# The last four output tiles are interleaved with the first expert block

### What is the reference?

```python
x = L0_attn_x                                   # (2, 8192, 1024) f32
xn = _layernorm(x)
# attention, 16 heads of 64
q, k, v = (einsum('bsd,dhk->bshk', xn, W) + b for each of q, k, v)
attn = softmax(einsum('bqhk,bshk->bhqs', q, k) / 8)
ctx = einsum('bhqs,bshk->bqhk', attn, v)
y = xn + einsum('bqhk,hkd->bqd', ctx, Wo) + bo
a = (y - mean(y)) * rsqrt(var(y) + 1e-3) * gamma + beta
# 8 experts, the best 2 for each token, F = 2048
p, idx = top_k(softmax(xn @ gate_w), 2); p = p / sum(p)
h = silu(xn @ gate_up_w[e][:, :F]) * (xn @ gate_up_w[e][:, F:])
f = sum over the two e of p * (h @ down_w[e])
out = x + a + f
```

### Which lines change?

Tiles 12 to 15 get the same transposes and projections in halves, in the same two PSUM banks, as tiles 0 to 11, on a clock of 64 virtual steps that begins when attention ends. In each step come first some of the 64 units (four matmuls each) of the gate-up of expert block 0, 12 in the first and 52 over the others. ScalarE copies the transposed context of these tiles and normalises their input, as it did, in pieces. The weights' buffer is split: pieces 0 to 3 keep theirs, pieces 4 and 5 lie where attention has buffers, and are loaded for block 0 when its last step is done. The three first transposing loads of the expert input are issued among the tiles' loads in the last pair. For all 16 tiles the inverse root of the second norm is made by GpSimd (add, then power -0.5) in place of a logarithm and an exponential on ScalarE. The diff leaves out declarations, and deleted bodies where only the new ones stand.

```diff
@@ -108,7 +108,7 @@
 SIDE = [side_work(order) for order in ORDER]
 
 
-TE = TQ - 4
+NE = TQ - 4
 TAIL_AT, TAIL_WIN = 4, 15
 
 
@@ -128,7 +128,20 @@
 PE_TAIL = tail_events([(("tr", 0), 0), (("tr", 1), 2)] + [(("wo", i), 4 + i * 11 // 18) for i in range(18)])
 DVE_TAIL = tail_events([(("ev", 0), 1), (("ev", 1), 3), (("xn", 0), 5), (("y", 0), 9), (("y", 1), 15),
                         (("norm", 0), 19), (("out", 0), 25)])
-ACT_TAIL = tail_events([(("rstd", 0), 24)])
+ACT_TAIL = tail_events([(("ev", 0), 1), (("ev", 1), 3), (("xn", 0), 5)])
+FIRST_FILL, FILL_STEPS = 12, 64
+def fill_units(v):
+    def done(n):
+        return FIRST_FILL + n * (4 * 16 - FIRST_FILL) // FILL_STEPS if n else 0
+    return list(range(done(v), done(v + 1)))
+TAIL_END = max(PE_TAIL) + 1
 
 
 def bank_use():
...
@@ -289,7 +302,8 @@
-        ring = at("ring", NPIECE * 8 * D, BF16, 82240)
+        ringu = at("ringu", 4 * 8 * D, BF16, 82240)
+        ringd = at("ringd", 2 * 8 * D, BF16, 0)
@@ -441,29 +451,28 @@
             E.wait_ge(t_k, gen_a(NP * NCH - 1, 0) + 1)
             E.wait_ge(t_v, NP * NCH)
             E.wait_ge(v_sr, 1)
-            for t in range(TQ):
-                if t >= 2:
-                    if t - 2 < TE:
-                        E.wait_ge(v_xf, t - 1)
-                    else:
-                        E.wait_ge(a_xf, t - 1 - TE)
-                    E.wait_ge(g_xb, t - 1)
-                E.dma_start(out=xre[:, (t % 2) * D:(t % 2 + 1) * D],
-                            in_=d_x[t * 128:(t + 1) * 128, :]).then_inc(d_o[t % 2], 16)
-            for i in range(2):
-                E.wait_ge(d_sx[i], 16 * TQ)
-            E.wait_ge(t_pv, NSTEP)
-            E.wait_ge(v_ct, NP * NQB)
-            E.wait_ge(t_ca, 2 * TE)
             def load_block(b):
                 E.dma_start_transpose(
                     out=xtb[:, (b % 3) * DC * BT:(b % 3 + 1) * DC * BT].bitcast(U16).rearrange("p (c n) -> p c n", c=DC),
                     in_=d_xs[b * BT:(b + 1) * BT, 0:D]).then_inc(d_xb[b % 3], 16)
 
-            for b in range(NBK):
-                if b >= 3:
-                    E.wait_ge(t_gu, 4 * (b - 2))
+            for t in range(TQ):
+                if t >= 2:
+                    if t - 2 < NE:
+                        E.wait_ge(v_xf, t - 1)
+                    else:
+                        E.wait_ge(a_xf, t - 1 - NE)
+                    E.wait_ge(g_xb, t - 1)
+                E.dma_start(out=xre[:, (t % 2) * D:(t % 2 + 1) * D],
+                            in_=d_x[t * 128:(t + 1) * 128, :]).then_inc(d_o[t % 2], 16)
+                if t == 6:
+                    for i in range(2):
+                        E.wait_ge(d_sx[i], 16 * TQ)
+                    for b in range(3):
+                        E.wait_ge(t_ca, 2 * (b + 1))
+                        load_block(b)
+            for b in range(3, NBK):
+                E.wait_ge(t_gu, 4 * (b - 2))
                 load_block(b)
             for i in range(2):
                 E.wait_ge(d_yw[i], 16 * ((NBK + 1 - i) // 2))
...
@@ -608,14 +617,38 @@
                 E.tensor_tensor(out=outst[:, (t % 2) * D:(t % 2 + 1) * D], in0=xre[:, (t % 2) * D:(t % 2 + 1) * D],
                                 in1=betr[:], op=ALU.add).then_inc(g_xb, 1)
 
+            def second_rstd(t):
+                E.wait_ge(v_ag2, t + 1)
+                i = t % 2
+                E.tensor_tensor(out=vare[:, i:i + 1], in0=mv2[:, 2 * i + 1:2 * i + 2], in1=constv[:, 1:2],
+                                op=ALU.add).then_inc(g_ve, 1)
+                E.wait_ge(g_ve, t + 1)
+                E.tensor_tensor(out=rstd2[:, i:i + 1], in0=vare[:, i:i + 1], in1=constv[:, 2:3],
+                                op=ALU.pow).then_inc(g_rs2, 1)
             add_beta(0)
             add_beta(1)
+            second_rstd(0)
             for t in range(TQ):
                 E.wait_ge(v_out, t + 1)
                 E.dma_start(out=d_out[t * 128:(t + 1) * 128, :],
                             in_=outst[:, (t % 2) * D:(t % 2 + 1) * D]).then_inc(d_ow[t % 2], 16)
+                if t == NE - 2:
+                    E.wait_ge(t_pv, NSTEP)
+                    load_ring(0, 4)
+                    load_ring(0, 5)
+                if t + 1 < TQ:
+                    second_rstd(t + 1)
                 if t + 2 < TQ:
                     add_beta(t + 2)
+                if t == NE:
+                    load_ring(1, 0)
+                    load_ring(1, 1)
+                elif t == NE + 1:
+                    load_ring(1, 2)
+                elif t == NE + 2:
+                    load_ring(1, 3)
 
             last_token = E.to_reg(Q - 1)
 
@@ -633,21 +666,16 @@
             E.wait_ge(v_sr, 1)
             for i in range(2):
                 E.wait_ge(d_ow[i], 16 * TQ // 2)
-            E.wait_ge(a_xf, TQ - TE)
-            load_ring(0, 4)
-            load_ring(0, 5)
-            for b in range(NBK):
+            for b in range(1, NBK):
 
                 if b + 1 < NBK:
                     load_ring(b + 1, 0)
-                if b:
-                    load_ring(b, 4)
-                    load_ring(b, 5)
+                load_ring(b, 4)
+                load_ring(b, 5)
                 if b + 1 < NBK:
                     load_ring(b + 1, 1)
                     load_ring(b + 1, 2)
-                if b:
-                    add_block(b - 1)
+                add_block(b - 1)
                 if b + 1 < NBK:
                     load_ring(b + 1, 3)
             add_block(NBK - 1)
...
@@ -835,75 +866,58 @@
             times_v(NSTEP - 2)
             times_v(NSTEP - 1)
 
...
+            def gate_up(b, u, parts):
+                n = 4 * b + u
+                for k in parts:
+                    if k == 0:
+                        E.wait_ge(d_w[u], 16 * (b + 1))
+                        if u == 0:
+                            E.wait_ge(d_xb[b % 3], 16 * (b // 3 + 1))
+                        if n >= 2:
+                            E.wait_ge(a_sil, n - 1)
+                            E.wait_ge(v_hid, n - 1)
+                        else:
+                            E.wait_ge(a_exp, NSTEP - 1 + n)
+                    s, q, half = k // 8, k // 2 % 4, k % 2
+                    o = (n % 2) * 1024 + (q // 2) * 512 + (2 * s + q % 2) * BT
+                    for c in range(4 * half, 4 * half + 4):
+                        xo = (b % 3) * DC * BT + c * BT
+                        wo = (u * 8 + s * 4 + q) * D + c * 128
+                        mm = E.matmul(psA[:, o:o + BT], ringu[:, wo:wo + 128], xtb[:, xo:xo + BT],
+                                      start=(s == 0 and q % 2 == 0 and c == 0),
+                                      stop=(s == 1 and q % 2 == 1 and c == DC - 1))
+                    if k == 15:
+                        mm.then_inc(t_gu, 1)
+            for v in range(TAIL_END - NSTEP):
+                if v < FILL_STEPS:
+                    for k in fill_units(v):
+                        gate_up(0, k // 16, [k % 16])
+                for what, t in PE_TAIL.get(NSTEP + v, ()):
+                    early_tile(t, *what)
             for kind, b, u in expert_steps():
                 if kind == "gu":
...
+                    if b:
+                        gate_up(b, u, range(16))
                 else:
                     E.wait_ge(v_hid, 4 * (b + 1))
                     if b >= 2:
                         E.wait_ge(v_y0, b - 1)
                         E.wait_ge(a_y, b - 1)
                     elif b == 0:
...
+                        E.wait_ge(v_cx, NP * NQB)
+                    else:
+                        E.wait_ge(v_ya, 2 * TQ)
                     for j in range(2):
                         E.wait_ge(d_w[4 + j], 16 * (b + 1))
                         for f in range(8):
                             fc = 8 * j + f
                             ho = (b % 2) * FC * BT + fc * BT
                             for dh in range(2):
...
+                                wo = fc * D + dh * 512
+                                mm = E.matmul(acc[(b % 2) * 2 + dh], hidb[:, ho:ho + BT], ringd[:, wo:wo + 512],
                                               start=(fc == 0), stop=(fc == FC - 1))
                         mm.then_inc(t_dp, 1)
 
...
@@ -948,61 +962,50 @@
                     evacuate_tile(n - 1)
             evacuate_tile(NT - 1)
 
...
             for g in range(NSTEP):
...
                 E.wait_ge(t_s, g + 1)
                 E.activation(pt[:, (g % 4) * 1024:(g % 4 + 1) * 1024], psA[:, (g % 2) * 1024:(g % 2 + 1) * 1024],
                              AF.Exp, bias=EXP_BIAS, scale=0.125).then_inc(a_exp, 1)
 
...
+            def late_tile(t, what, half):
+                i = t % 2
+                if what == "ev":
+                    E.wait_ge(t_ca, 2 * t + half + 1)
+                    E.wait_ge(t_wa, 2 * (t - 1))
+                    E.activation(ctxt[:, i * D + half * 512:i * D + half * 512 + 512],
+                                 (psK if half == 0 else psV)[:], AF.Copy).then_inc(a_ca, 1)
+                else:
```

(129 more changed lines are left out.)

### What does the profiler show before the change?

One profiled execution on the slowest core, in us unless ns is written; L12 is line 12 of the kernel. 1 busy time (PEld: TensorE's weight loads), 2 busy tenths in 40 slices (PEclk: granted clock), 3 DMA queues, 4 the chain that ended last, 5 costly groups with the idle time before them and its releaser, 6 DMA issues.

```text
span 3103.7 us, 90922 instructions; the slowest of 8 cores (3040.7 to 3103.7 us)
## 1 busy us (share of the span) xinstructions
PE 2893.8 (93%) x38146; PEld 1817.1 (59%) x38146; DVE 619.2 (20%) x1077; ACT 2180.8 (70%) x2446; POOL 476.5 (15%) x529
## 2 busy tenths in 40 slices
PE   5689999999999999999999998999799999999998
PEld 3455555555555555555555554444577777877786
DVE  6721111111111111111111111255311111111111
ACT  6789999999999999999999999998111111111111
POOL 1000000001001000010000001011233333333332
PEclk9799999999999999999999999999899999999999
DMA  9973326657656667676575564112366466367620
GB/s 277 289 213 129 137 69 134 159 133 160 147 133 158 154 147 139 145 156 134 129 151 110 132 151 151 35 70 70 112 194 188 75 162 195 64 165 197 194 43 3
DMA packets 136392, 434.84 MB, mean 140 GB/s; under 512 B 77056, under 2 KB 77264, under 8 KB 103744
## 3 DMA queue, kind: packets, MB, share of 16 engines
q0 software_dynamic: 67888, 264.64, 37.4%
q1 hardware_dynamic: 68112, 164.38, 17.7%
HBM read 852.55 MB, written 169.66 MB: 329 GB/s over the span
## 4 chain that ended last, share of the span: by engine, by line
PE 76%; ACT 10%; DMA 7%; issue 4%; DVE 3%; SPq 0%; DVEq 0%; POOLq 0%; ACTq 0%; POOL 0%
PE psB L763 20%; PE psA L745 18%; PE psA L888 16%; ACT pt L964 9%; PE psK L667 6%; PE psV L675 6%; DMA ring<-wsc,widx 5%; PE psB L906 4%; DMA xst<-x 2%; PE psK L906 2%; PE psV L906 2%; PE psK L671 2%; ACT xnTs L934 1%; DVE cx L1261 0%; DVE stats L1016 0%
## 5 line engine op out<-in xcount | busy, mean ns | idle before, releaser
L964 ACT ACTIVATE pt<-psA 128x1024 bf16<-128x1024 f32 x2048 | 1904.3, 1047 | 55.7 <-PE psA L745 49.1
L763 PEld LDWEIGHTS psB<-vx,pt 128*128 128x128 bf16 x16384 | 614.3, 98 | 502.2 <-issue 502.0
L763 PE MATMUL psB<-vx,pt 128*128 128x65 bf16 x16384 | 862.4, 195 | 31.0 <-issue 14.8
L745 PE MATMUL psA<-qt,kt 64*128 64x512 bf16 x4096 | 802.8, 387 | 30.3 <-ACT pt L964 25.5
L888 PE MATMUL psA<-xtb,ring 128*128 128x128 bf16 x9984 | 588.6, 222 | 53.1 <-DMA ring<-wsc,widx 40.0
L888 PEld LDWEIGHTS psA<-xtb,ring 128*128 128x128 bf16 x9984 | 579.2, 100 | 68.7 <-issue 59.3
L1001 ACT ACTIVATE silb<-psA 128x512 f32<-128x512 f32 x156 | 93.1, 597 | 529.0 <-PE psA L888 524.4
L745 PEld LDWEIGHTS psA<-qt,kt 64*128 64x128 bf16 x4096 | 202.2, 92 | 430.8 <-issue 343.5
L667 PE MATMUL psK<-xnTs,wqkv 128*128 128x512 bf16 x1024 | 372.4, 397 | 13.5 <-DVE kt L1026 8.1
L675 PE MATMUL psV<-wqkv,xnTs 128*128 128x128 bf16 x4096 | 365.6, 219 | 0.1
L586 POOL DMA_INDIRECT ring<-wsc,widx x234 | 233.8, 999 | 577.6 <-PE psA L888 351.4
(11 more groups left out here) (185 smaller groups left out, 1141.5 us busy)
## 6 DMA issues: line engine op xcount, KB each, us to landing
xnTs<-xnT SPq DMA_DIRECT2D x91, 1024.0 KB
wsc<-gate_up POOLq DMA_DIRECT2D x64, 1024.0 KB, 9.6
xst<-x SPq DMA_DIRECT2D x64, 512.0 KB, 14.1
wsc<-down POOLq DMA_DIRECT2D x32, 1024.0 KB, 9.4
xnT<-xnTs SPq DMA_DIRECT2D x16, 1024.0 KB, 11.1
xs<-zero POOLq DMA_DIRECT2D x13, 792.0 KB, 4.6
xre<-x SPq DMA_DIRECT2D x16, 512.0 KB
out<-outst POOLq DMA_DIRECT2D x16, 512.0 KB, 3.1
```

The costliest lines, as they stand in the source:

```text
L745: mm = E.matmul(psA[:, o:o + 512], kt[p % 2][hh * 64:hh * 64 + 64, kc * 128:(kc + 1) * 128], qt_[p % 2][hh * 64:hh * 64 + 64, qb * 512:(qb ...
L763: mm = E.matmul(psB[:, hh * 512 + j * 65:hh * 512 + j * 65 + 65], pt[:, po:po + 128], vx[p % 2][:, vo:vo + 65], start=(kc == 0 and j == 0) ...
L964: E.activation(pt[:, (g % 4) * 1024:(g % 4 + 1) * 1024], psA[:, (g % 2) * 1024:(g % 2 + 1) * 1024], AF.Exp, bias=EXP_BIAS, scale=0.125).th ...
```

### What were the times without the change?

| | |
|---|---|
| time, median of three runs | 3088.16 us (3075.64 to 3091.96) |
| span of the profiled execution, slowest core | 3103.7 us |
| spans of the eight cores in it | 3040.7 to 3103.7 us |
| PE busy | 2893.8 us (93%) |
| ACT busy | 2180.8 us (70%) |
| DVE busy | 619.2 us (20%) |
| POOL busy | 476.5 us (15%) |
| DMA, mean | 140 GB/s |

### What happened to the run time?

Change in run time: -0.72%.

| | before | after |
|---|---|---|
| time, median of six runs | 3084.78 us (3074.21 to 3091.96) | 3060.68 us (3051.21 to 3115.41) |
| ratio to before | | 0.9928 [0.9906, 0.9951] |
| span of the profiled execution, slowest core | 3103.7 us | 3056.0 us |
| last head pair, the faster four cores | 247.6 to 248.1 us | 247.8 to 247.9 us |
| the stage (below), median of eight cores | 73.3 us | 50.1 us |

The ratio makes the kernel 0.72% faster, 22 us of 3085.

The account below looks back on a forecast made before the run. The prediction took waits, not TensorE, to bound the stretch after attention: 37 us, 3.6 us and 6.91 us make 48 in place of 73, 25 us less; with 3 us from the last head pair, 3061 us, range 3043 to 3078.

Parts of the forecast that it names:

- What bound the stage before: End of attention to first down projection, 73 us: last store (3.35 us), weight pieces queued after it, TensorE waiting for them.
- the down matmuls: Block 0's down projection on TensorE at the end of the stretch after attention, counted at 6.91 us.
- What was waited for before: After attention, TensorE was said to wait until 2216.94 us for the weight pieces queued after the last store.
- the quarter of block 1: A quarter of expert block 1's work on TensorE, counted at 3.6 us in the stretch after attention.
- The sum for the stage: End of attention to end of first down projection: 37 us, 3.6 us and 6.91 us, 48 us in place of 73.
- The gate-up matmuls and the four tiles: TensorE after attention: 14.4 us gate-up, 18.8 us tiles, about 2 us last context block, 2 us waits: 37 us.
- the waits: TensorE's waits left among the four tiles and the gate-up after attention, put at 2 us.
- VectorE's work fits beside it: After attention, VectorE's 33.6 us of work were to fit beside TensorE's 48 us.
- The root on GpSimd gains 3 us in the last pair: Last head pair: logarithm and exponential (0.29, 0.20 us) leave full ScalarE, 5 us for 11 tiles, 3 counted.
- The way to the other side: Ordered VectorE and GpSimd queues and moved transposes make interleaving follow the old ladder, exponentials lose time: 3095 us; slower 0.05.

### Why was the prediction right?

The prediction was 3061 us, the time is 3060.68 us. The direction holds, and the mechanism does; one term was wrong and one a little off. That the two times agree to 0.3 us is luck: 27 us were taken off a first median of 3088.16 us, where the measured gain is 22 us and the median of six runs before is 3084.78 us.

**What bound the stage before: right, and the main cause.** The prediction put the end of the stage on a queue: last store, then the load of the down pieces behind it, then the down matmuls. From the last exponential of attention to the end of the first down matmuls the kernel took 73.3 us before and 50.1 us after (medians of the eight cores), 23.2 us less. The time fell by 22 us (ratio 0.9928 [0.9906, 0.9951]) and the median of the eight cores by 20 us, so nearly all of it reached the end, as forecast. Its main cause is that the down pieces are loaded when attention ends and not behind the last store: with that load alone put back the stretch took 69.2 us, so 19.1 us of the 23.2 were gone, and TensorE waited 17.9 us in one piece for the weights. The interleaving is the second part: with it alone undone the stretch took 61.0 us, 10.9 us more. With both undone it took 74.3 us. The median of the eight cores ranks them alike: 3043.0 us after, 3050.0 us without the interleaving, 3058.0 us with the late load, 3064.2 us with both undone, 3062.8 us before. The time of the slowest core does not separate the two, with 3074 us for either. With the late load the interleaving buys little, as the end then hangs on the last store, and that one is issued later with it (46.4 us after attention's last exponential, 42.0 us with both undone).

**What was waited for before: right, one step later than told.** The wait that ended at 2216.94 us was for the first index load of block 1, which moves nothing but stood behind the two down pieces in GpSimd's queue. The quarter of block 1 came behind this wait:

```profile
2217.49 5.59 PE psA L888 x64
```

It took 5.59 us, at a mean granted clock of 0.64 from 2217.5 to 2223 us, and 3.57 us after. These 2 us are a part of the 73.3 us of before.

**The sum for the stage: 48 us forecast, 50.1 us measured.** The gate-up matmuls and the four tiles were put at 37 us with waits; they took 39 us, from 2149.10 to 2187.96 us on core 6. The term that was too small is the waits: 2 us were allowed for, and TensorE waited 3.8 us for ScalarE's copies of the transposed context, 0.5 us for the last exponential and 0.3 us for VectorE. 1.98 us of that is one wait, in which ScalarE loads a table and does the SiLU of the first gate-up part ahead of the copy. The down matmuls took the 6.91 us of before, and the quarter of block 1 took 3.57 us where 3.6 were counted. 32 down matmuls of 512 columns in 6.91 us are 0.216 us each. The Trainium skill, TensorE: Matmul & The Clock Gate, section "Wait — 56ns, not 53.3ns?", has 215.7 ns from start to start at 2.4 GHz, and the trace agrees.

**VectorE's work fits beside it: right.** It was busy for 32.91 us in the 50.5 us window, with the same work as before.

**The root on GpSimd gains 3 us in the last pair: wrong, it gains nothing.** Attention's last head pair took 247.6 to 248.1 us before and 247.8 to 247.9 us after, on the four cores of each profile that ran faster; with the root of the eleven tiles put back on ScalarE it took 247.6 to 248.0 us. ScalarE was as full as the prediction has it, with 196.32 us busy of 200, and the chain of before even runs through the root:

```profile
1950.00:2150.00 200.00, 191.68 (x2345) 92.76 (x2343) 87.72 (x127) 196.32 (x225) 29.11 (x20) 1.00 0.17 58
```

The step that failed is that time taken off a full ScalarE is time won, with 3 of 5 us counted because "TensorE is nearly full there too". The root stands among the steps that carry projection matmuls, and there TensorE needs 0.89 to 1.10 us a step, 1.04 us on the mean, and ScalarE 0.90 us. ScalarE makes up the root's 0.5 us within a few steps; with the root gone TensorE sets the same pace.

**The way to the other side did not come.** With the transposing loads of the expert input within it the last pair is as long as before (247.8 to 247.9 us), and the queues of VectorE and GpSimd did not hold TensorE up: of its 4.6 us of waits in the stage 0.3 us are for VectorE.

### What carries over to other kernels?

Follow the chain back from the first operation that waits for a transfer to the place where the transfer is issued, and ask what stands ahead of it in that queue: here a load that only needed a free buffer stood behind a store that only needed to land. Work that fills the holes of a ladder and a load that is moved out of its tail can be worth far less one by one (at most 5 and 13 us of the stage here) than together (24 us), so try them together before one is given up. Before an operation is moved off a busy engine, add up for the steps where it stands what every other engine needs there. Neither the busy share over the stretch (98%) nor the chain, which ran through the operation, told here that the next engine needed as long.

### What did the runs show of the hardware?

A store that is issued behind a bulk load lands late. A store of 512 KB lands in 3.3 us (median) in this kernel. The one that was issued while the two down pieces came in took 10.08 us in the kernel without interleaving (core 3), and 10.2 us (core 6) and 7.8 us (core 3) after. With the pieces loaded late the longest store on these cores took 5.9 us (core 6) and 6.7 us (core 3). The store stands in the queue of the pieces, GpSimd's; whether it waits there for its turn or shares the bandwidth with them is not shown. An index load that moved nothing landed 13.34 us after its issue behind the same two pieces.

GpSimd held VectorE up in one place of the stage after (start us, us, engine):

```profile
2155.66 2.34 POOL L617 TENSOR_TENSOR outst<-xre,betr 128x1024 f32<-128x1024 f32 x1
2155.85 3.24 DVE L1300 SCALAR_TENSOR_TENSOR outst<-yf,rstd,outst 128x1024 f32<-128x1024 f32 x1
```

The same VectorE operation takes 1.28 us elsewhere. Here it took 3.24 us and ended 1.1 us behind GpSimd's addition, which had begun 0.2 us before it: 2155.85 + 3.24 = 2159.09, and 2155.66 + 2.34 = 2158.00. The Trainium skill, SBUF — State Buffer, section "Who interferes with whom", says that a VectorE instruction with two inputs in SBUF contends with a GpSimd instruction that reads SBUF, and that the issue order decides which of them blocks the other. The trace agrees: GpSimd's addition came first and kept its usual length (2.34 us, 2.35 us elsewhere), and VectorE's operation took 3.24 us.

TensorE's clock costs a second time behind a wait. After 17.9 us without a matmul the granted clock was 0.52, mostly the level of 1.2 GHz, for 4.5 us, and 32 down matmuls took 9.15 us in place of 6.91 us. In the kernel before the clock had fallen to 0.50 in the wait for the weights, and the 64 matmuls behind it took 5.59 us in place of 3.57 us. Taking the wait away gave these 2 us as well.
